# Attention biases carried by a constant input feature instead of bias matmuls

## The edit

A layer-normed row sums to zero, so its last feature is minus the sum of the others. The attention rows now hold 127 features and a 1. Every weight has its last row subtracted from the others (a matmul by a shift matrix), and the bias stands in the last row. For the folded query and key weights the elu's +1 is added to that row by a second matmul of one row; the exponentials then take a bias of -1. Bias matmuls of K, V and the output go, the ReLU passes of ScalarE go, Q needs one VectorE pass per half instead of two, and bo is added to the experts' b2 (a row's two gates sum to 1).

```diff
@@ set-up, GpSimd
+            link(nc.gpsimd.memset(last_row[:], 0.0))
+            link(nc.gpsimd.memset(last_row[0:1, P - 1:P], 1.0))
+            link(nc.gpsimd.memset(shift[:], -1.0))
+            keep(shift[:], ALU.is_equal, 1 - P, [[0, P]], 1)
+            link(nc.gpsimd.tensor_tensor(shift[:], shift[:], ident[:], ALU.add))
+            nc.gpsimd.memset(shift[:, P - 1:P], 0.0).then_inc(s_shift, 1)
...
-            G.tensor_copy(BK_REP, spread(bqk_sb[:, 1:2], 1, P))
...
-            for n in range(2):
-                pool.wait_ge(s_bpart, n + 1)
-                G.tensor_tensor(B_REST, B_REST if n else B_REP, BIAS3[:], ALU.subtract).then_inc(s_brest, 1)
-                pool.wait_ge(s_brest, n + 1)
+            pool.wait_ge(s_late, 16 * 3)
+            G.tensor_tensor(b2_sb[:], b2_sb[:], spread(bo_rep[:].unsqueeze(1), 1, E), ALU.add).then_inc(s_b2, 1)
@@ set-up, ScalarE
-            nc.scalar.copy(WT, bank[3][:, 0:2 * P]).then_inc(s_wtc, 1)
+            for n in range(2):
+                nc.scalar.copy(WT[:, n * P:n * P + D - 1], bank[3][:, n * P:n * P + D - 1])
+            nc.scalar.copy(WT.rearrange("p (n d) -> p n d", n=2)[:, :, D - 1], bqk_sb[:]).then_inc(s_wtc, 1)
...
+                nc.scalar.copy(Wv_hi[:], bank[7][:, 0:D])
                 nc.scalar.copy(FOLD[:, 0, :], bank[4][:])
-                nc.scalar.copy(FOLD[:, 1, :], bank[5][:]).then_inc(s_folded, 1)
+                nc.scalar.copy(FOLD[:, 1, :], bank[5][:])
+                nc.scalar.copy(V_FOLD, bank[7][:, 0:D]).then_inc(s_folded, 1)
...
-                if g == 2:
-                    folded_biases()
-                    act.wait_ge(s_folded, 2)
-                if g in (3, 5, 7):
-                    bias_part(g // 2 - 1)
@@ attention step, ScalarE
-                        for c in (2 * h, 2 * h + 1):
-                            last = nc.scalar.activation(EQ[:, c, :], psQ[h][:, (c % 2) * NJ * P:(c % 2 + 1) * NJ * P],
-                                                        ACT.Relu, bias=q_nbias[:, c:c + 1], scale=-1.0)
-                        last.then_inc(s_act, 1)
-                        act.wait_ge(s_act, 2 * b + h + 1)
-                        nc.scalar.activation(EQ[:, 2 * h:2 * h + 2, :], EQ[:, 2 * h:2 * h + 2, :], ACT.Exp,
-                                             scale=-1.0).then_inc(eq_ready, 1)
+                        nc.scalar.activation(EQ[:, 2 * h:2 * h + 2, :].rearrange("p c n -> p (c n)"), psQ[h][:],
+                                             ACT.Exp, bias=neg1[:, 0:1]).then_inc(eq_ready, 1)
@@ attention rows and step, VectorE
-                        last = normalise(b * NJ + j, XN[:, parity(b), j, :])
+                        last = normalise(b * NJ + j, XA[:, parity(b), j, 0:D - 1], D - 1)
...
-                        for c in (2 * h, 2 * h + 1):
-                            last = V.scalar_tensor_tensor(QF[:, u, c, :], psQ[h][:, (c % 2) * NJ * P:(c % 2 + 1) * NJ * P],
-                                                          q_bias1[:, c:c + 1], EQ[:, c, :], ALU.add, ALU.max)
-                        last.then_inc(qf_ready, 1)
+                        half = slice(2 * h, 2 * h + 2)
+                        V.scalar_tensor_tensor(QF[:, u, half, :].rearrange("p c n -> p (c n)"),
+                                               EQ[:, half, :].rearrange("p c n -> p (c n)"), 1.0, psQ[h][:],
+                                               ALU.min, ALU.max).then_inc(qf_ready, 1)
@@ set-up, TensorE
-            nc.tensor.transpose(bank[3][:, 0:P], Wq_sb[:], ident[:])
-            nc.tensor.transpose(bank[3][:, P:2 * P], Wk_sb[:], ident[:]).then_inc(s_wt, 1)
+            pe.wait_ge(s_shift, 1)
+            mm(bank[3][:, 0:P], Wq_sb[:], shift[:], start=True, stop=True)
+            mm(bank[3][:, P:2 * P], Wk_sb[:], shift[:], start=True, stop=True).then_inc(s_wt, 1)
+            mm(bank[7][:, 0:D], shift[:], Wv_sb[:], start=True, stop=False)
+            mm(bank[7][:, 0:D], last_row[0:1, :], BV_ROW[0:1, :], start=False, stop=True)
...
-            mm(bank[4][:], WT[:, 0:P], RB, start=True, stop=True)
-            mm(bank[5][:], WT[:, P:2 * P], RB, start=True, stop=True).then_inc(s_fold, 1)
+            for n in range(2):
+                mm(bank[4 + n][:], WT[:, n * P:(n + 1) * P], RB, start=True, stop=False)
+                last = mm(bank[4 + n][:], last_row[0:1, :], ones32[0:1, :], start=False, stop=True)
+            last.then_inc(s_fold, 1)
...
-            mm(bank[7][:], BK_REP, RB, start=True, stop=True)
-            for c in range(NC):
-                last = mm(bank[6][:, c:c + 1], RB[:, c * P:(c + 1) * P], bqk_sb[:, 0:1], start=True, stop=True)
-            last.then_inc(s_fold, 1)
@@ attention step, TensorE
-                return passes(psK[j][:], (pick3[:], BIAS3[:, 0:FEAT]), (lo, WkR_hi[:]), (hi, WkR_lo[:]), (hi, WkR_hi[:]))
+                return passes(psK[j][:], (lo, WkR_hi[:]), (hi, WkR_lo[:]), (hi, WkR_hi[:]))
...
-                        mm(to, pick3[:], BIAS3[:, FEAT:FEAT + D], start=True, stop=False)
-                        last = three(to, xT_hi[:, u, at], xT_lo[:, u, at], Wv_hi[:], Wv_lo[:], first=False)
+                        last = three(to, xT_hi[:, u, at], xT_lo[:, u, at], Wv_hi[:], Wv_lo[:])
...
-                        mm(to, pick3[:], BIAS3[:, FEAT + D:NBIAS], start=True, stop=False)
-                        last = mm(to, OT_sb[:, j * P:(j + 1) * P], Wo_sb[:], start=False, stop=True)
+                        last = mm(to, OT_sb[:, j * P:(j + 1) * P], Wo_sb[:], start=True, stop=True)
```

More of the change, by code:

```diff
@@ L88, in program @@
         QF = sb("QF", [P, 2, NC, NJ * P])
-        NBIAS = FEAT + 2 * D
+        XA = sb("XA", [P, 2, NJ, D])
         FOLD = W1h[:, :, :, :].rearrange("p e c a -> p (e c a)").bitcast(f32)[:, 0:2 * FEAT].rearrange(
             "p (a n) -> p a n", a=2)
-        B_REST = W1l[:, :, :, :].rearrange("p e c a -> p (e c a)").bitcast(f32)[:, 0:NBIAS]
+        V_FOLD = W1l[:, :, :, :].rearrange("p e c a -> p (e c a)").bitcast(f32)[:, 0:D]
         RB = EK[:, 0, :]
         WT = EK[:, 1, 0:2 * P]
-        BK_REP = EK[:, 1, 2 * P:3 * P]
+        BV_ROW = EK[:, 1, 2 * P:3 * P]
         XTR = EQ[:, :, :].rearrange("p c n -> p (c n)").rearrange("p (u n) -> p u n", u=2)
@@ L100, in program @@
         QFflat = QF[:, :, :, :].rearrange("p a b c -> p (a b c)")
-        B_REP = KFflat[:, 0:NBIAS]
         TMP = WRAW[:, 2 * E * HID:]
@@ L110, in program @@
         Hs = QFflat.bitcast(f16).rearrange("p (u s n) -> p u s n", u=2, s=2)
-        BIAS3 = sb("BIAS3", [P, NBIAS], bf16)
-        pick3 = sb("pick3", [P, P], bf16)
+        bo_rep = sb("bo_rep", [P, D])
+        shift = sb("shift", [P, P])
+        last_row = sb("last_row", [P, P])
         WqR_hi, WqR_lo = sb("WqR_hi", [P, FEAT], f32r), sb("WqR_lo", [P, FEAT], f32r)
@@ L119, in program @@
         bqk_sb = sb("bqk_sb", [P, 2])
-        q_bias1, q_nbias = sb("q_bias1", [P, NC]), sb("q_nbias", [P, NC])
         b1_sb, b1s = sb("b1_sb", [P, E, HCH]), sb("b1s", [P, E, HCH])
@@ L168, in program @@
         s_const, s_pre, s_prefilled = sem("constants_made"), sem("prefill_made"), sem("slots_prefilled")
-        s_wt, s_wtc, s_rb, s_fold, s_folded, s_bias = (sem(n) for n in (
-            "w_transposed", "w_transposed_copied", "rb_built", "folded", "fold_read", "bias_parts_made"))
+        s_wt, s_wtc, s_rb, s_fold, s_folded = (sem(n) for n in (
+            "w_transposed", "w_transposed_copied", "rb_built", "folded", "fold_read"))
         s_var, s_sqrt = sem("variance_ready"), sem("sqrt_ready")
@@ L177, in program @@
             "gate_difference", "gate_exp", "onehot_ready", "prefixes_done", "prefixes_read", "slots_ready"))
-        s_bpart, s_brest = sem("bias_part"), sem("bias_rest")
+        s_shift, s_wlo, s_b2 = sem("shift_made"), sem("weights_lo"), sem("b2_with_bo")
         s_scat = sem("rows_scattered")
@@ L290, in keep @@
                                              pattern=pattern, channel_multiplier=mult))
-            for t in (ident, upper, ones, pick3, ones32, bd_mask, head_mask, VA):
+            for t in (ident, upper, ones, ones32, bd_mask, head_mask, VA, XA):
                 nc.gpsimd.memset(t[:], 1.0)
@@ L305, in _ @@
             keep(upper[:], ALU.is_gt, 0, [[1, P]], -1)
[L307 to L310, removed]
             nc.gpsimd.iota(rank8[:], pattern=[[-1, E]], base=E, channel_multiplier=0,
@@ L327, in _ @@
             G.tensor_tensor(WkR_lo[:], FOLD[:, 1, :], WkR_hi[:].bitcast(f32), ALU.subtract)
-            pool.wait_ge(s_folded, 2)
-            G.tensor_tensor(Wv_lo[:], Wv_sb[:], Wv_hi[:].bitcast(f32), ALU.subtract)
-            for n in range(2):
-                pool.wait_ge(s_bpart, n + 1)
-                G.tensor_tensor(B_REST, B_REST if n else B_REP, BIAS3[:], ALU.subtract).then_inc(s_brest, 1)
-                pool.wait_ge(s_brest, n + 1)
+            G.tensor_tensor(Wv_lo[:], V_FOLD, Wv_hi[:].bitcast(f32), ALU.subtract).then_inc(s_wlo, 1)
+            pool.wait_ge(s_late, 16 * 3)
```

(20 more changed lines are left out.)

## The program it belongs to

```
xn = layernorm(x)                                   # no scale, no shift: a row sums to 0
q, k, v = xn @ Wq + bq, xn @ Wk + bk, xn @ Wv + bv  # 16 heads of 8
phi(z) = (elu(z @ R) + 1) / 16                      # R: 8 x 32, per head
kv = phi(k)^T v;  attn = phi(q) kv / max(phi(q) . sum phi(k), 1e-6)
attn = attn @ Wo + bo
ffn = sum over the best 2 of 8 experts of gate_e * (relu(xn @ W1_e + b1_e) @ W2_e + b2_e)
out = x + attn + ffn
```

## The kernel as it stood

| what | value |
|---|---|
| measured times | 351.49 us median (351.39 to 353.93) |
| span of the profiled execution | 349.9 us |
| busy share PE, PEld, DVE, ACT, POOL | 83%, 77%, 76%, 55%, 48% |
| GpSimd scatters (L342) x64 | 63.1 us busy, on the chain from 76.98 to 158.29 us |
| load of the sorted rows on the chain | 160.59 us, for 20.93 us |
| granted TensorE clock, 30 to 40 us; 50 to 160 us | 0.50; 1.00 |
| the same, in the slice of the page from 183.7 to 192.4 us | 0.6 |
| DVE busy, 50 to 60 us; 80 to 90 us | 8.97 us; 8.16 us |
| exponential of K from PSUM, 128x512 (L442) | 687 ns mean |
| exponential of Q from SBUF, 128x512 (L457) | 631 ns mean |
| K pass of VectorE, 128x512 (L646) | 678 ns mean |
| copy of Wv to its high part (L403) | 316 ns |
| copy of both transposed weights in one (L371) | 372 ns |

### One profiled run, no edit

How to read it: one execution, slowest core, us unless ns; L and a number is a source line. 1 busy time by engine, 2 the same in 40 slices (tenths; PEclk the granted TensorE clock), 3 DMA queues, 4 the chain that set the end, 5 groups by cost and what they waited for, 6 DMA issues and landing times.

```text
span 349.9 us, 8725 instructions
## 1 busy us (share of the span) xinstructions
PE 289.8 (83%) x2782; PEld 268.5 (77%) x2798; DVE 267.4 (76%) x567; ACT 191.0 (55%) x425; POOL 168.0 (48%) x179
## 2 busy tenths in 40 slices
PE   0479999999999999999959898999899799897000
PEld 0159888999999999999958797898799699896000
DVE  1889798899888788887771699499499499898075
ACT  0376576776666577777950665466366366562000
POOL 7133000017777777771000077477487577777300
PEclk9995589999999999999996999899899899999655
DMA  6999600001111111116960001001001001010298
GB/s 194 312 378 312 245 0 2 1 2 54 55 53 53 57 53 48 53 53 160 296 156 2 1 34 46 32 34 47 30 33 45 38 30 42 29 39 23 74 340 307
DMA packets 28892, 32.90 MB, mean 94 GB/s; under 512 B 5169, under 2 KB 20022, under 8 KB 28864
## 3 DMA queue, kind: packets, MB, share of 16 engines
q1 hardware_dynamic: 21552, 23.10, 20.8%
q0 software_dynamic: 4544, 8.47, 6.9%
q10 hardware_dynamic: 2768, 0.96, 1.2%
HBM read 16.64 MB, written 16.79 MB: 96 GB/s over the span
## 4 chain that ended last, share of the span: by engine, by line
PE 43%; POOL 19%; issue 12%; DMA 10%; DVE 9%; ACT 2%; ACTq 2%; POOLq 0%; DVEq 0%; SPq 0%
POOL slot_rows L342 18%; DMA SLOT_ROWS<-slot_rows 6%; PE bank L1054 5%; PE bank L1056 4%; PE bank L1070 4%; PE bank L1069 4%; PE bank L1055 4%; PE bank L1071 4%; PE bank L904 4%; PE bank L1041 3%; PE bank L889 2%; PE bank L942 2%; DMA SLOT_ROWS<-expert_results 2%; PE bank L880 2%; ACTq L362 1%
## 5 line engine op out<-in xcount | busy, mean ns | idle before, releaser
L350 POOL DMA_INDIRECT expert_results<-WRAW,SLOT_ROWS x78 | 90.7, 1163 | 77.8 <-DVE WRAW L830 65.3
L342 POOL DMA_INDIRECT slot_rows<-SLOT_ROWS,slot_i x64 | 63.1, 985 | 60.6 <-DVE slot_i L774 41.4
L491 ACT ACTIVATE KF<-bank,b1s 128x256 f32<-128x256 f32 x156 | 61.1, 474 | 41.9 <-PE bank L1056 40.4
L1069 PE MATMUL bank<-W2h,QF 128*128 x312 | 57.9, 226 | 1.6 <-DVE QF L797 1.6
L1070 PE MATMUL bank<-W2l,QF 128*128 x312 | 57.6, 225 | 0.0
L1071 PE MATMUL bank<-W2h,QF 128*128 x312 | 57.5, 225 | 0.0
L942 PEld LDWEIGHTS bank<-VA,KF 128*128 128x128 f32 x256 | 48.3, 198 | 5.7 <-issue 1.0
L797 DVE TENSOR_TENSOR QF<-KF,QF 128x1024 f16<-128x1024 f32 x39 | 47.8, 1225 | 1.4
L1054 PE MATMUL bank<-XTS,W1l 128*128 128x256 f16 x156 | 43.9, 281 | 0.4 <-issue 0.2
L1056 PE MATMUL bank<-XTS,W1h 128*128 128x256 f16 x156 | 44.2, 283 | 0.0
L1055 PE MATMUL bank<-XTS,W1h 128*128 128x256 f16 x156 | 43.9, 282 | 0.0
(11 more groups left out here) (194 smaller groups left out, 685.5 us busy)
## 6 DMA issues: line engine op xcount, KB each, us to landing
slot_rows<-PREFILL SPq DMA_DIRECT2D x20, 260.0 KB, 3.2
SLOT_ROWS<-slot_rows SPq DMA_DIRECT2D x1, 5070.0 KB, 20.9
WRAW<-in_L_ffn_W SPq DMA_DIRECT2D x2, 2048.0 KB, 12.8
SLOT_ROWS<-expert_results SPq DMA_DIRECT2D x16, 256.0 KB, 6.0
X<-in_L_attn_x SPq DMA_DIRECT2D x4, 512.0 KB, 8.2
out<-X SPq DMA_DIRECT2D x8, 256.0 KB, 5.4
expert_results<-WRAW,SLOT_ROWS POOLq DMA_INDIRECT x78
slot_rows<-SLOT_ROWS,slot_i POOLq DMA_INDIRECT x64, 2.3
```

Of the source, the lines that this page charges most:

```text
L342: nc.gpsimd.indirect_dma_start(rows_dram, bass.IndirectOffsetOnAxis(ap=slot_i[:, c:c + 1], axis=0), XS[:, c // NT, c % NT, :], None).then_ ...
L350: nc.gpsimd.indirect_dma_start(y_dram, bass.IndirectOffsetOnAxis(ap=ids[:, t, D:D + 1], axis=0), YT[:, t, :], None, bounds_check=NO_ROW - ...
L491: last = nc.scalar.activation(Hf[:, u, c * TS:(c + 1) * TS], up_bank(u, c), ACT.Relu, bias=b1s[:, ds(e, 1), c:c + 1].rearrange("p a c -> p ...
L1069: mm(to, hl, hi, start=(c == 0), stop=False)
```

## A guess before measuring

The start of the scatters, set by set-up, router and attention steps 0 to 3, and work behind the load were taken to bound the kernel. Terms +3.7, -5.3 and -0.4 gave -2.0 us, hence 349.5 us, range 346.0 to 353.0.

## On the chip

Slower: a run takes 0.64% more time than it did.

The changed kernel took 353.93 us (median of 11 runs) beside 351.54 us for the kernel before (11 runs); the ratio is 1.0064, with a 95% interval of 1.0033 to 1.0095. It became slower by 0.64%, about 2.3 us. The forecast was 349.5 us.

The account below looks back on a forecast made before the run.

Parts of the forecast that it names:

- What bounds the end: Until slots are known, set-up, router and attention steps 0 to 3 set the end; only the scatters' start or work behind the load counts.
- The saving of the later steps: Attention steps 4 to 15: what the change saves there only lengthens TensorE's 3.0 us wait for the load.
- The set-up term: In front of the first router transposes: second fold matmuls 2.6 us, split copy 0.5, V copies 0.6; sum +3.7 us.
- the second pair of fold matmuls: Second 512-column fp32 matmul per folded weight, before the first router transposes; may run at the higher clock, taken as 2.6 us.
- The split copies: Set-up: the split copy of the transposed weights was to cost about 0.5 us more.
- The term of the first four attention steps: Steps 0 to 3: bias matmuls save some 2.5 us, ReLU and Q passes about 0.95 us three times; sum -5.3 us.
- The term behind the load: Steps 16 and 17, behind the load, lose four small bias matmuls and some waiting: -0.4 us.
- The way to the other side: Added fp32 matmuls all at 1.71 us, set-up 5 us later, VectorE holding the saving to 3 us: 353.5 us.

## Review

### Why the prediction was wrong

The forecast was 349.5 us with a range of 346.0 to 353.0; the time is 353.93 us. The direction was wrong: a small gain was forecast, and the kernel became 0.64% slower.

The main cause is the pair of one-row, 512-column fp32 matmuls that adds the 1 to the folded Q and K weights, in front of the first router transposes. Left out of the changed kernel, it gives 348.96 us, 0.59% below the kernel before; added alone to the kernel before, it costs 1.64%, 356.73 us. Most of its price goes when the same pair is given 128 rows, all zero in the stationary matrix except the one that holds the 1 (all zero in the kernel before, where nothing is to be added). The scatters then start 3.6 us earlier in the changed kernel, where the pair delays them by 4.7 us, and 3.7 us earlier in the kernel before, where it delays them by 5.8 us. There the cost in time falls from 1.64% to 0.27%; in the changed kernel the ratio falls from 1.0064 to 1.0025, with intervals that overlap. Two things change with 128 rows: TensorE reaches its higher clock inside the fold, and each matmul follows the one ahead 0.3 us sooner even at the lower clock, as its weights are loaded beneath it.

Point by point:

- What bounds the end was right: the start of the scatters, which wait for set-up, router and the first attention steps. It moved from 76.98 to 79.58 us, the end of the load by 2.04 us and the span by 2.2 us. The saving of the later steps went into TensorE's wait for the load, 9.8 us in place of 3.0, as foreseen.
- The set-up term, +3.7 us, is the step that failed; it measured +6.7 us (first K matmuls at 48.85 in place of 42.16 us). For the second pair of fold matmuls the prediction took 2.6 us, on the ground that it may run at the higher clock. All four matmuls ran at the lower one, 2.0 us each, so that the folds took 8.0 us in place of 3.9. The first transposes came 4.9 us later (23.33 in place of 18.44 us); the other 0.8 us fell before the first fold, in the matmuls that subtract the last rows and fold V. The split copies, priced at 0.5 us, ended at 14.74 us, before the first fold began at 15.32, and cost nothing there. Until the fourth group's transposes another 2.4 us were lost, 1.9 of them in VectorE's work ahead of these (next point) and 0.3 in ScalarE's copies. The rest of the router stage gave 0.6 us back.
- The sum of bo and b2 had no term at all. It looked free, because GpSimd was idle. It ran at 30.68 us for 2.34 us beside four normalising passes of VectorE, which were on the chain and took 4.03 us in place of 2.09; with the sum moved behind the scatters the four took 1.99 us, the scatters started 2.0 us earlier, and the median was 351.64 us. The Trainium skill, "SBUF — State Buffer", section "Who interferes with whom", says that VectorE and GpSimd share one pair of ports and that a VectorE pass of the tensor_scalar kind in a two-port mode is blocked by a GpSimd instruction that holds it. The trace agrees: four such passes take 1.11 us alone and 4.03 us beside GpSimd; that they ran in such a mode is not shown by it.
- The term of the first four attention steps, -5.3 us for bias matmuls, ReLU passes and a VectorE pass that go, had the right sign and was too large: from the first K matmul to the slot numbers 33.9 us became 29.9 us, -4.0 us. Step 0 saved nothing: from the first K matmul in TensorE's timeline to the transposes that open step 1 it took 6.1 us in both, and TensorE came to its higher pace 5.6 us after that matmul in place of 4.4. Step 1 saved 1.8 us, steps 2 and 3 0.7 us each, as did the rest of the way to the slot numbers. In steady state, from 83 us on, a step takes 7.90 us where it took 8.57, -0.67 us, close to the 0.70 us of bias matmuls that TensorE, busy nearly all the time there, no longer runs. So the ReLU passes were counted too dearly: a pass on the chain of waits where several engines take turns is not worth its full length when another engine limits the step.
- The term behind the load, -0.4 us, measured +0.2 us between the two profiles, less than this stretch varies between kernels (below).
- The way to the other side that the prediction named, fold matmuls at the slow pace, a set-up that comes 5 us later and a saving of 3 us, with 353.5 us, is the one that came. That its number lies so near is partly luck: the set-up came 6.7 us later, 2.0 us of it through the sum on GpSimd, which had no place in it, and the steps saved 4.0 us. It had no chance of its own; the 0.12 stood for a loss of over 1%, more than this way gives, and the range ended 0.9 us too low. The rows that should have warned were there: the two folds before took 2.08 and 1.71 us and the four transposes behind them 0.96 us, where the higher clock gives 0.86 and 0.45 us (the folds and transposes with 128-row matmuls in the changed kernel). So the pace had not risen within either fold.

What stays open: the time did not fall by all that the scatters gained. With 128-row matmuls in the changed kernel the load ended at 179.83 us, 3.7 us earlier, but the way from there to the last result scatter's transfer took 146.8 us in place of 144.8 in the profiles. After its wait for the load TensorE restarts at the lower pace (granted clock 0.50 from 180 to 190 us in both), and in that run it came back later (0.72 against 0.97 from 190 to 200 us). With the pair left out it was late too, 0.70. The length of the wait does not decide it: with the sum on GpSimd moved, TensorE waited 9.8 us as in the changed kernel, and the clock was 1.00 from 190 to 200 us. Each kernel has one profile, so whether the late return belongs to the kernel or to the execution is not shown; it also hides whether the two set-up gains add in time. Nor do the runs part the two things that 128 rows change: whether the clock rises for the rows themselves or for the loads beneath the matmuls stays open.

### What to carry to other kernels

A matmul that is put in front of the critical chain is to be priced at the slow pace, with its weight load, and with what it does to the pace of everything behind it; a one-row matmul of 512 columns cost 2.0 us, no less than a full one at the same pace (1.71 us with its weights loaded in time), and TensorE stayed slow besides. Where such a matmul is wanted early, try feeding it all rows (zeros included), which cost 0.27% here in place of 1.64%, or put the constant in elsewhere. A small sum on an idle GpSimd is not free while VectorE's passes are on the chain: put it where VectorE's time does not count.

### What the runs showed of the hardware

- TensorE was busy without a gap from 13 to 26 us in the changed kernel, with one-row matmuls among the folds, and stayed at 1.2 GHz; with 128-row matmuls in their place, zeros in all but one row, it rose to 2.4 GHz within the second of them (512-column matmuls of 2.00, then 1.38, 0.86 and 0.86 us). In the kernel before the same pair decided the same way. In the profiles of the three kernels with the one-row pair in the fold of the query and key weights the first eight router matmuls took 1.88 us; in the five without it, 0.96 to 1.12 us. The Trainium skill, "TensorE: Matmul & The Clock Gate", section "Part 1: The HAM clock gate", gives these two levels and says that the slow one is the default which activity lifts; the trace agrees on the levels, 1.71 us against 0.86 us for equal 128-row matmuls.
- Where one-row and 128-row matmuls of 512 columns took turns, weights were loaded only when the matmul ahead had ended, and matmul followed matmul after 2.00 us; with 128 rows throughout they were loaded beneath it, and the next began after 1.71 us, both at the lower clock (the pair added to the kernel before).
- The granted clock was shown as 1.00 in stretches in which matmuls took the length they have at 0.50: the changed kernel from 30 to 40 us, and the kernel before with the one-row pair from 20 to 50 us. The windows of TensorE in that last kernel (stretch and its length, busy us with the count, granted clock, DMA share, GB/s):

```profile
20.00:30.00 10.00, 10.00 (x31) 1.00 1.03 340
30.00:40.00 10.00, 9.98 (x50) 1.00 1.01 375
```

and with the 128-row pair, where the fall is on record:

```profile
20.00:30.00 10.00, 7.76 (x48) 0.88 1.06 343
30.00:40.00 10.00, 9.77 (x47) 0.50 1.00 366
```
